# Cross-attention and routed experts on one core: compact query and key projections widened by 0/1 matmuls, and a later place for the row scatters

### What does this kernel compute?

```python
def xattn(q_in, kv, mask):                       # DIM 128, 16 heads of 8
    q = heads(q_in @ Wq + bq); k = heads(kv @ Wk + bk); v = heads(kv @ Wv + bv)
    score = einsum('bhqd,bhkd->bhqk', q, k) / sqrt(8)
    score = where(mask, -1e30, score)
    return merge(softmax(score) @ v) @ Wo + bo

def ffn(x):                                      # 8 experts, the best 2 of each token
    probs = softmax(x @ Wr.T); topv, topi = top_k(probs, 2)
    ce = sum(topv[..., None] * one_hot(topi, 8))
    return sum_e ce[..., e] * (gelu(x @ W1[e] + b1[e]) @ W2[e] + b2[e])

x = x + xattn(layernorm(x), ctx, mask)
x = x + ffn(layernorm(x))
```

### Which lines change?

The projections are made at their compact width: eight matmuls for each chunk, one slot earlier, into one bank, which ScalarE and VectorE split into an upper part (comp hi) and a lower one (comp lo). 0/1 matrices (selq, selk) then place them on the wide rows by twenty matmuls, and ScalarE alone copies the wide rows out of PSUM. The split of the transposed input moves from GpSimd (out of SBUF) to ScalarE and VectorE (out of PSUM). The scatters of a chunk's rows are issued one slot later, once the copies of the query blocks have landed, with four buffers in place of two, and the loop bodies hold four slots in place of two. The scores by query are spread over five steps of the slot in place of four. The diff is cut to its core.

```diff
-        rows = [sb(f"rows{k}", [P, 2, 2, ROW]) for k in range(2)]
-        xcT = [sb(f"xcT{k}", [P, N2 + KW]) for k in range(2)]
+        rows = [sb(f"rows{k}", [P, 2, 2, ROW]) for k in range(4)]
+        ctxT = [sb(f"ctxT{k}", [P, K2]) for k in range(2)]
         xcTh = [sb(f"xcTh{k}", [P, N2 + KW], F32R) for k in range(2)]
         xcTl = [sb(f"xcTl{k}", [P, N2 + KW], F32R) for k in range(2)]
-        part = [sb(f"part{k}", [P, 2 * N2], F32R) for k in range(2)]
+        comp = [sb(f"comp{k}", [P, N2 + KW], F32R) for k in ("hi", "lo")]
         qs = [sb(f"qs{k}", [P, 2, G, S], F32R) for k in range(2)]
         ks = [sb(f"ks{k}", [P, G, K2], F32R) for k in range(2)]
...
-        wq3 = [sb(f"wq{k}", [P, G, J, R], F32R) for k in ("hi", "lo")]
-        wk3 = [sb(f"wk{k}", [P, G, J, R], F32R) for k in ("hi", "lo")]
-        wst = [o[:].rearrange("p g (j r) -> p g j r", j=J) for o in ots]
+        wq2 = [sb(f"wq{k}", [P, D], F32R) for k in ("hi", "lo")]
+        wk2 = [sb(f"wk{k}", [P, D], F32R) for k in ("hi", "lo")]
+        selq = [sb(f"selq{k}", [P, G, J, R], F32R) for k in ("hi", "lo")]
+        selk = [sb(f"selk{k}", [P, G, J, R], F32R) for k in ("hi", "lo")]
...
+            def scatter(r):
+
+                alone(pool, pos_done, r.count(1, 1))
+                for bk in range(4):
+                    g.indirect_dma_start(xd, bass.IndirectOffsetOnAxis(ap=posi[r.phase][:, bk:bk + 1], axis=0),
+                                         rows[r.phase][:, bk // 2, bk % 2, :], None,
+                                         bounds_check=SPARE - 1, oob_is_err=False).then_inc(scat[r.phase], 16)
 
             def slot(s, n):
...
-                if exists(n, 2):
-
-                    k = c.parity
-                    pool.wait_ge(tx_taken, c.count(1, 1))
-                    if n is None or n >= 0:
-                        alone(pool, w_full, s.count(12, 4))
-                    g.tensor_scalar(xcTh[k][:, :], xcT[k][:, :], 1.0, 0.0, ALU.mult, ALU.add).then_inc(hi_done, 1)
-                    alone(pool, hi_done, c.count(1, 1))
-                    g.tensor_tensor(xcTl[k][:, :], xcT[k][:, :], xcTh[k][:, :], ALU.subtract).then_inc(hl_done, 1)
...
+                if exists(n, -3) and (n is None or n <= NCH):
+                    if exists(n, 1):
+                        alone(pool, qblk[1 - s.parity], (s + 1).uses(64))
+                    scatter(s + -3)
...
+                if n is not None and n >= NCH:
+                    scatter(s + -2)
...
-                def unsplit(u):
-
-                    dve.wait_ge(w_part, c.count(4, u + 1))
-                    gs = slice(2 * (u % 2), 2 * (u % 2) + 2)
-                    if u < 2:
-                        views = ks[k][:, gs, :], *(w[:, 0:2 * KW].rearrange("p (g n) -> p g n", g=2)[:, :, 0:K2]
-                                                   for w in (wide[u % 3], part[u % 2]))
-                    else:
-                        views = qs[k][:, :, gs, :], *(w[:, 0:2 * N2].rearrange("p (g b q) -> p b g q", g=2, b=2)
-                                                      for w in (wide[u % 3], part[u % 2]))
-                    v.tensor_tensor(*views, ALU.subtract).then_inc(w_free, 1)
+                def lower_qk():
+                    if not exists(n, 2):
+                        return
+
+                    f = s + 2
+                    dve.wait_ge(comp_hi, f.count(1, 1))
+                    if n != -2:
+                        dve.wait_ge(unit_full, c.count(4, 4))
+                    v.tensor_tensor(comp[1][:, :], wide[2][:, :], comp[0][:, :], ALU.subtract).then_inc(comp_lo, 1)
 
                 def best(u):
                     b, gg = divmod(u, G)
-                    dve.wait_ge(w_full, c.count(12, 5 + u))
-                    v.tensor_reduce(mx[:, b, gg, :], wide[(4 + u) % 3][:, 0:J * KL].rearrange("p (j k) -> p j k", j=J),
+                    dve.wait_ge(w_full, c.count(8, u + 1))
+                    v.tensor_reduce(mx[:, b, gg, :], wide[BQ[u]][:, 0:J * KL].rearrange("p (j k) -> p j k", j=J),
...
                 route(0)
-                if exists(n, 1):
-                    unsplit(0)
-                    route(1)
-                    unsplit(1)
-                else:
-                    route(1)
+                route(1)
                 route(2)
                 route(3)
...
+                if exists(n, 2):
+
+                    f = s + 2
+                    dve.wait_ge(hi_done, f.count(2, 2))
+                    v.tensor_tensor(xcTl[f.parity][:, 0:N2 + K2], small[1][:, 0:N2 + K2], xcTh[f.parity][:, 0:N2 + K2], ALU.subtract).then_inc(tx_taken, 1)
                 for u in range(8):
+                    if u == 7:
+                        lower_qk()
                     if exists(n, 1):
...
+                    dve.wait_ge(qblk[k], c.uses(64))
...
+            wide_rows = ident[:, :].rearrange("p (g j d) -> p g j d", g=G, j=J)
+            for select, kinds in zip((*selq, *selk), ((0, 1), (2,), (0, 2), (1,))):
+                for kind in kinds:
+                    put(v.tensor_copy(select[:, :, :, DH * kind:DH * kind + DH], wide_rows))
+            put(v.tensor_copy(augk[0:3, :, MHI:MLO + 1], ident[0:3, 0:1].rearrange("p (j r) -> p j r", j=1).to_broadcast([3, J, 2])))
+            put(v.tensor_scalar(augk[0:3, :, MSK:MSK + 1], ident[0:3, 2:3].rearrange("p (j r) -> p j r", j=1).to_broadcast([3, J, 1]), MASKED, None, ALU.mult))
...
-            def halve(c, u, n):
-
-                if n == -1 and u == 0:
-                    act.wait_ge(prep, 1)
-                act.wait_ge(w_full, c.count(12, u + 1))
-                if u >= 2:
-                    act.wait_ge(w_free, c.count(12, u - 1))
-                width, used = ((KW, K2), (N2, N2))[u // 2]
-                dst, src = (w[:, 0:2 * width].rearrange("p (g n) -> p g n", g=2)[:, :, 0:used] for w in (part[u % 2], wide[u % 3]))
-                a.activation(dst, src, ACT.Identity, scale=rowsel[1 - u // 2][:, 0:1]).then_inc(w_part, 1)
+            for raw, halves in ((1, wk2), (0, wq2)):
+                a.activation(halves[0][:, :], wraw[:, raw, :], ACT.Copy).then_inc(wst_hi, 1)
+
+            def upper_qk(s, n):
+                f = s + 2
+                act.wait_ge(comp_full, f.count(1, 1))
+                if n != -2:
+                    act.wait_ge(unit_full, (s + 1).count(4, 4))
+                a.activation(comp[0][:, :], wide[2][:, :], ACT.Copy).then_inc(comp_hi, 1)
+
+            def rows_out(c, u, n):
+
+                act.wait_ge(unit_full, c.count(4, u + 1))
+                gs = slice(2 * (u % 2), 2 * (u % 2) + 2)
+                src = wide[u % 3][:, :].rearrange("p (g n) -> p g n", g=2)
+                if u < 2:
+                    a.activation(ks[c.parity][:, gs, :], src[:, :, 0:K2], ACT.Copy).then_inc(unit_free, 1)
+                else:
+                    a.activation(qs[c.parity][:, :, gs, :], src.rearrange("p g (b q) -> p b g q", b=2), ACT.Identity,
+                                 bias=qcol[:, 0:1]).then_inc(unit_free, 1)
 
...
-                        halve(c, t + 1, n)
+                        rows_out(c, t + 1, n)
+                    if t == 5 and exists(n, 2):
+                        upper_qk(s, n)
...
-                        a.activation(xcT[f.parity][:, 0:N2 + K2], small[1][:, 0:N2 + K2], ACT.Copy).then_inc(tx_taken, 1)
+                        a.activation(xcTh[f.parity][:, 0:N2 + K2], small[1][:, 0:N2 + K2], ACT.Copy).then_inc(hi_done, 1)
+                        a.activation(ctxT[f.parity][:, :], small[1][:, N2:N2 + K2], ACT.Copy).then_inc(hi_done, 1)
...
-            def project(c, u, n):
-
-                k = c.parity
-                halves, cols, am = (((wk3, slice(N2, N2 + KW), aug[1]), (wq3, slice(0, N2), aug[0]))[u // 2])
-                width = (KW, N2)[u // 2]
-                if n == -1 and u == 0:
+            def project(s, n):
+
+                f = s + 2
+                k = f.parity
+                if n == -2:
                     pe.wait_ge(prep, 1)
-                if n != -1:
-                    pe.wait_ge(w_free, c.count(12, u - 2))
-                elif u == 3:
-                    pe.wait_ge(w_free, 1)
+                else:
+                    pe.wait_ge(w_free, (s + 1).count(8, 5))
+                pe.wait_ge(tx_taken, f.count(1, 1))
+                for (hi, lo), cols, add in ((wq2, slice(0, N2), bias[0]), (wk2, slice(N2, N2 + KW), bias[1])):
+                    dst = wide[2][:, cols]
+                    t_.matmul(dst, hi[:, :], xcTh[k][:, cols], start=True, stop=False)
+                    t_.matmul(dst, hi[:, :], xcTl[k][:, cols], start=False, stop=False)
+                    t_.matmul(dst, lo[:, :], xcTh[k][:, cols], start=False, stop=False)
+                    last = t_.matmul(dst, add[:, :], ones2[:, :], start=False, stop=True)
+                last.then_inc(comp_full, 1)
+
+            def spread(c, u, n):
+
                 if u == 0:
-                    pe.wait_ge(hl_done, c.count(1, 1))
```

(90 more changed lines are left out.)

107 lines of the change are left out of this document (39 added, 68 removed).

### Where does the old version spend its time?

One profiled execution on the slowest core, in us unless ns is written; L12 is line 12 of the kernel. 1 busy time (PEld: TensorE's weight loads), 2 busy tenths in 40 slices (PEclk: granted clock), 3 DMA queues, 4 the chain that ended last, 5 costly groups with the idle time before them and its releaser, 6 DMA issues.

```text
span 1133.2 us, 23998 instructions
## 1 busy us (share of the span) xinstructions
PE 852.9 (75%) x5926; PEld 592.7 (52%) x5926; DVE 766.9 (68%) x2536; ACT 535.5 (47%) x1001; POOL 480.8 (42%) x705
## 2 busy tenths in 40 slices
PE   0679888888878888888888787509788888888700
PEld 0455655655645555555555455307666666666600
DVE  8767768778778678687787876635555655565535
ACT  1244444454454444444544534207676776777500
POOL 7132343342433433433324443542665665656620
PEclk9888898899999989999999978558999999999955
DMA  1353232232332322322323334446656666656449
GB/s 44 82 131 89 69 84 73 72 83 67 88 79 57 91 74 62 87 74 77 83 63 93 89 104 135 149 170 196 207 177 182 208 196 200 209 174 211 131 141 304
DMA packets 154718, 138.82 MB, mean 122 GB/s; under 512 B 25742, under 2 KB 122363, under 8 KB 153660
## 3 DMA queue, kind: packets, MB, share of 16 engines
q1 hardware_dynamic: 137148, 117.15, 36.8%
q0 software_dynamic: 9088, 17.07, 4.3%
q10 hardware_dynamic: 8448, 4.20, 1.2%
HBM read 72.61 MB, written 33.92 MB: 94 GB/s over the span
## 4 chain that ended last, share of the span: by engine, by line
PE 34%; DVE 21%; issue 16%; DMA 12%; SPq 8%; ACT 4%; POOL 3%; DVEq 1%; ACTq 1%; POOLq 0%; another core or an unknown queue 0%
PE bank L1148 5%; DVE mx L606 5%; DMA b2tile<-bsb 5%; PE bank L1138 4%; PE bank L1158 3%; PE bank L1104 3%; POOL yd L536 3%; DMA qb<-negm 2%; PE bank L1121 2%; PE bank L1098 2%; DMA wsp<-yd 2%; DVE vyy L623 2%; PE bank L1100 2%; PE bank L1099 2%; ACT part L962 2%
## 5 line engine op out<-in xcount | busy, mean ns | idle before, releaser
L536 POOL DMA_INDIRECT yd<-vs,idn x156 | 161.2, 1033 | 120.9 <-DVE vs L914 83.5
L969 ACT ACTIVATE pt<-bank 120x512 f32<-120x512 f32 x256 | 146.5, 603 | 108.5 <-PE bank L1148 106.7
L504 POOL DMA_INDIRECT xd<-rows,posi x128 | 126.6, 989 | 159.1 <-DVE posi L685 123.5
L894 DVE TENSOR_TENSOR qb<-hid,qb 128x512 fp32r<-128x512 f32 x156 | 108.5, 696 | 117.8 <-ACT hid L1054 69.3
L606 DVE TENSOR_REDUCE mx<-bank 128x4 f32<-128x480 f32 x256 | 160.9, 650 | 6.2 <-PE bank L1138 6.0
L1051 ACT ACTIVATE qb<-bank,b1tile 128x512 fp32r<-128x512 f32 x156 | 107.7, 690 | 84.3 <-PE bank L1313 65.2
L1138 PE MATMUL bank<-kb,qs 128*128 128x480 f32 x256 | 109.1, 477 | 50.3 <-DVE mx L606 28.1
L1158 PE MATMUL bank<-pt,vs 120*32 120x128 f32 x2048 | 116.7, 302 | 31.1 <-ACT pt L969 28.2
L1148 PE MATMUL bank<-qb,ks 128*120 128x512 f32 x256 | 126.4, 514 | 5.4 <-DMA qb<-negm 5.2
L601 DVE TENSOR_TENSOR qs<-bank,part 128x512 fp32r<-128x512 f32 x64 | 44.2, 691 | 102.7 <-ACT part L962 102.7
L1054 ACT ACTIVATE hid<-bank,b1tile 128x512 f32<-128x512 f32 x156 | 106.6, 683 | 0.0
(11 more groups left out here) (192 smaller groups left out, 2086.4 us busy)
## 6 DMA issues: line engine op xcount, KB each, us to landing
kb<-wd SPq DMA_DIRECT2D x78, 512.0 KB
qb<-qs SPq DMA_DIRECT2D x128, 128.0 KB, 2.4
kb<-ks SPq DMA_DIRECT2D x128, 120.0 KB
rows<-xd SPq DMA_DIRECT2D x39, 264.0 KB
wd<-wsp SPq DMA_DIRECT2D x8, 1024.0 KB
xres<-in_x SPq DMA_DIRECT2D x32, 128.0 KB
hid<-in_L_ffn_W SPq DMA_DIRECT2D x16, 256.0 KB
pt<-yd SPq DMA_DIRECT2D x16, 256.0 KB, 5.3
```

The source lines that it names most:

```text
L504: g.indirect_dma_start(xd, bass.IndirectOffsetOnAxis(ap=posi[r.parity][:, bk:bk + 1], axis=0), rows[r.parity][:, bk // 2, bk % 2, :], None ...
L536: g.indirect_dma_start(yd, bass.IndirectOffsetOnAxis(ap=idn[k][:, j:j + 1], axis=0), yrow[k][:, j, :], None, bounds_check=2 * NTOK - 1, oo ...
L894: v.tensor_tensor(hhl[:, 1, c, :], hid[:, c % 2, :], hhl[:, 0, c, :], ALU.subtract).then_inc(h_lo, 1)
L969: a.activation(pt[t % NP][:].rearrange("p j q -> p (j q)"), scores[t % 2][0:KL, :], ACT.Exp, scale=SCALE).then_inc(exp_done, 1)
```

### How fast was the old version?

| | |
|---|---|
| time, median of 3 | 1133.27 us |
| profiled execution: its own time / its span | 1134.96 us / 1133.2 us |
| busy, share of the span | TensorE 75%, VectorE 68%, ScalarE 47%, GpSimd 42% |
| mean granted TensorE clock | 0.909 |
| chain that ended last | TensorE 34%, VectorE 21%, issue 16%, DMA 12%, SyncE's queue 8%, ScalarE 4%, GpSimd 3% |
| DMA | 154,718 packets, 138.82 MB |

### What was predicted before the run?

No engine is full; the chain passes between TensorE and VectorE. A slot gains 1.4 + 0.7 + 0.2 + 0.1 - 1.4 = 1.0 us at best, about 0.7 expected, 21 us over 30 slots: 1112 us, between 1088 and 1138.

### Did it help?

The kernel now needs 2.7% more time.

| | before | changed |
|---|---|---|
| time, median of 10 runs each | 1133.98 us (1131.76 to 1138.24) | 1167.38 us (1155.85 to 1175.2) |
| ratio to before | 1 | 1.0269, 95% interval 1.0235 to 1.0303 |
| span of the profiled execution | 1133.2 us | 1165.4 us |
| busy: TensorE, VectorE, ScalarE, GpSimd | 75%, 68%, 47%, 42% | 74%, 60%, 47%, 36% |
| mean granted TensorE clock | 0.909 | 0.877 |

The change made the kernel 2.7% slower. The first of the experts' tiles starts at 810.6 us in place of 771.3, 39.3 us later, and the experts' part is 7.1 us shorter (354.8 in place of 361.9 us).

A forecast was written before the change was run, and what follows sets the result against it.

The forecast's parts named there:

- two subtractions of 0.7 us on VectorE: Second half of a slot: two one-bank subtractions ahead of or among the maxima add 1.4 us to the chain.
- TensorE has slack: Second half of a slot: the eight compact matmuls (1.0 us) move there and were counted at no cost.
- forecast to fall by 0.5 us: TensorE's busy time in a slot falls by only 0.5 us, so about 0.7 us of gain was expected.
- The strongest way to the other side: Maxima start later, behind copies and the new subtraction; VectorE's second half sets the slot: 0.5 us more, 1148 us; slower 0.17.
- forecast gain of 21 us: Attention part: about 0.7 us gained in a slot, 21 us over 30 slots.
- 2.1 us counted for 12 fewer matmuls and a subtraction less: First half: 32 projection matmuls become 20, 1.4 us less; the subtraction behind the last wide row goes, 0.70 us.
- 0.1 us of gain: First new subtraction waits for two ScalarE copies, while part of VectorE's layer norm slides into the first half: net 0.1 us.
- a guess of 0.2 us: Scatters leave the time of the negated maxima's DMA (1.97 us): 0.2 us gained in a slot from less contention.

### Why was the prediction wrong?

**The main cause.** The compact projection needs a trip that the kernel before didn't have: TensorE makes it, ScalarE copies the upper part, VectorE subtracts for the lower part. What stands behind the trip in an engine's queue waits for it: in the changed kernel ScalarE stood idle for 5.67 us ahead of that copy, and the exponentials behind it, whose scores were made by 399.73 us, started at 402.48. Behind the trip stood two exponentials, the last scores by query and the last maximum: 3.2 us pass from the start of the seventh maximum to that of the eighth, 0.6 us in the kernel before. With the trip left out for all chunks but the first, and all else as in the change, the kernel took 1129.3 us beside 1131.04 for the kernel before (ratio 0.9996, 0.9965 to 1.0026), against 1.0269 for the change. So the trip costs 0.027 of 1134 us, 31 us, 1.0 us for each chunk, and that is the whole of the net loss; its own work (eight matmuls, a copy of 0.60 us, a subtraction of 0.69 us) is in this figure. That its place counts, and not the work alone, is shown by moving it: with the same work the ratio was 1.066 one step later, 1.027 in the change and 1.016 behind everything of its step (in the two moved forms the scores by query also came in four steps in place of five).

**The step that failed.** The prediction counted what comes as two subtractions of 0.7 us on VectorE, and put the eight compact matmuls where "TensorE has slack", at no cost. That step added busy times and left out the trip's waits. Its sizes were right (the two subtractions took 0.69 and 0.68 us). TensorE can make the compact projection only when the fifth maximum has freed the bank; then come ScalarE's copy and VectorE's subtraction in turn. VectorE was in fact busy 14.0 us of a slot in place of 15.6 (124.64 and 150.83 of 200 us, by slots of 22.4 and 20.7 us), and the kernel was slower: what stood behind a late result counted for more than the sum of work. TensorE's busy time, forecast to fall by 0.5 us, rose from 17.6 to 18.3 us a slot, at a granted clock of 0.89 in place of 0.97. The strongest way to the other side was misplaced as well: the prediction had the maxima start later, and they start 1.1 us earlier (11.5 us into a slot, before 12.6) and end later.

**The gain that didn't come.** The forecast of 1112 us was missed by 55 us, and the trip is 31 of them. Most of the rest is the forecast gain of 21 us: without the trip the kernel took the time of the kernel before (ratio 0.9996). Of the 2.1 us counted for 12 fewer matmuls and a subtraction less, ahead of the maxima, 1.1 us came. Against it stood a stop of VectorE of 2.7 us in every fourth slot, 0.7 us a slot, which the prediction didn't have, and VectorE's wait for ScalarE's two copies of the transposed input, 1.7 us a slot (15.4 us in nine slots), which it had counted, together with layer norm work that moves to the first half, as 0.1 us of gain.

**The length of the loop body: left out.** The diff puts four slots in a body in place of two, and the prediction gave that no time. Done alone in the kernel before, it cost 2.0% (ratio 1.0198, 1.0143 to 1.0253). VectorE then stands still at the loop's branch with nothing to wait for, and 33 instruction loads come between 200 and 640 us, where there was one. The traces have 257 instructions of VectorE in a body of two of the kernel before, 500 in its body of four and 479 in that of the changed kernel. The Trainium skill ("Runtime: NRT & Kernel Launch", section "Instruction fetch mechanics") says that most engines hold 512 instructions, refilled in blocks of 256, that TensorE holds 2048, and that a taken branch to a place outside forces a load before the engine goes on. The traces fit that in part: the body of 257 instructions has one load in 440 us, those of 479 and 500 have 33 and a stop of VectorE of 2.6 to 2.9 us at each branch, and the stop of TensorE beside it (2.7 us) is a wait for VectorE. But both counts lie a little under 512, and no run here shows where between 257 and 479 the loads begin. With the scatters at their old place the longer body cost nothing that can be measured (1.0696 with four, 1.0701 with two), though the stops were there (2.7 us), so its share in the change as a whole isn't settled. It may be large: the changed kernel's slots with the branch take 24.8 us and the others 21.5, against 20.7 before, and without the trip 25.1 and 20.1. So without the trip three slots of four are faster than before, and the fourth takes that back. The changed kernel with late scatters and bodies of two slots, which would tell whether short bodies alone undo the loss, wasn't run.

**The scatters: a guess of 0.2 us, in fact a condition for the rest.** With the scatters alone put back, the changed kernel rose from a ratio of 1.0269 to 1.0696. The reason isn't the negated maxima's DMA, as the prediction had it: TensorE waited for that DMA 1.0 us in 200 us with the scatters put back, and 1.2 us in the kernel before. What the traces show beside the slower time is that TensorE's completions reach the other engines late (3.1 us on average, 4.8 us at most) while GpSimd issues its scatters in the first half of a slot, and 0.8 us late in the changed kernel, which issues them in the second half. That this lateness makes the difference is likely but not shown. The kernel before has it too (2.9 us on average); moving the scatters there gained nothing (1.0256 with the move, 1.0198 without, both with bodies of four), but left it at 2.0 us on average, so what it costs that kernel stays open.

**The order on ScalarE** is a part of the trip's price: with its copy behind the exponentials of step 6 the ratio was 1.016 (1.0101 to 1.0219).

**What stays open.** The parts don't add up: each was measured in one surrounding, and moving one changes what the others wait for. The 7.1 us that the experts' part became shorter weren't tested. What inside the chip holds TensorE's completions back wasn't tested either.

### What carries over to other kernels?

Before splitting a projection in two steps, draw the trip of the intermediate result through every engine, and look for what stands behind each of its stations in that engine's queue; saved busy time (here 1.6 us of VectorE in each slot) says nothing of it. Count the instructions of a loop body on each engine before making it longer. When a result seems to reach a waiting engine late, compare the modelled end of the matmul with the semaphore's count, and look at what GpSimd is issuing at that time.

### What the hardware did that wasn't expected

- TensorE's completions can arrive late while GpSimd issues indirect DMAs. In the compact kernel with two-slot bodies and the old place of the scatters, four of them ran from 404.4 to 409.2 us; matmuls that ended from 406.3 us on by the profile were counted only from 410.3 us on. In the kernel before this came in every slot between 200 and 640 us (2.9 us on average). It isn't so wherever they are issued: in the changed kernel the same four took as long (4.9 us), and the most delayed count came 1.2 us late. In several of these places the profile marks the waiter's idle time as "remote".
- VectorE's stop at the loop's branch is 2.6 to 3.0 us in the kernels with bodies of four slots, with at least one instruction load of 8 KB in it, and comes once in each pass of the loop.
- A lower granted clock went with no longer time: it was 0.97 in the kernel before and 0.85 in the one without the trip between 300 and 500 us, and both took the same time (ratio 0.9996). The changed kernel had 0.89 there and was slower, so the clock alone doesn't explain the loss. What a higher clock would have given either wasn't measured.
